# Attention: sums and scores share four pairs of PSUM banks, whole steps of four heads on VectorE, sums four steps behind

### What does this kernel compute?

```python
def polynomial_attention(q, k, v, degree, is_causal):     # degree = 4
    a = jnp.einsum('bhnd,bhmd->bhnm', q, k) ** degree
    if is_causal:
        a = jnp.tril(a)
    denom = jnp.sum(a, axis=-1, keepdims=True)
    return jnp.einsum('bhnm,bhmd->bhnd', a / denom, v)
```

### What was edited?

Four pairs of PSUM banks now form one set. Three of them hold scores; the fourth holds the sums of the chunk at hand, numerators in its first bank and denominators in its second. At each chunk end the scores' pair 0 and the sums' pair change places, so that the next chunk sums into another pair than the one that is being copied. The scores that first use the released pair wait for the copy; the first numerators wait for the square that last read theirs. One ScalarE instruction copies both banks, into one of two buffers. VectorE raises all four heads of a step in one instruction; on the diagonal it raises first and then masks the corner of 128 queries with one multiplication. Off the diagonal, at every third step, ScalarE raises the second half. The sums run four steps behind the scores instead of two, and the squares have eight half buffers instead of four. Reciprocals and surveys of the weights keep their work and move to whole steps.

```diff
-        QBUF, SQBUF, POWBUF, LAG = 2, 4, 12, 5
-        SCOREBUF = 3
-        WEIGH_LAG = 2
+        QBUF = 2
         PAIR = 2
         HALVES = HPG // PAIR
+        SQBUF, POWBUF = 8, 12
+        SCOREBUF = 3
+        WEIGH_LAG = 4
         PIECES = 4
         PIECE = CHUNK // PIECES
-        APART = 3
...
-        squares = [sb(f"squares{i}", [P, PAIR, CHUNK]) for i in range(SQBUF)]
-        powers = [sb(f"powers{i}", [P, PAIR, CHUNK]) for i in range(POWBUF)]
+        squares = sb("squares", [P, SQBUF * PAIR, CHUNK])
+        powers = sb("powers", [P, POWBUF * PAIR, CHUNK])
...
+        totals = [sb(f"totals{i}", [P, 2, CHUNK]) for i in range(2)]
...
-        num = sb("num", [P, CHUNK])
-        den = sb("den", [P, CHUNK])
-        score_ps = [ctx.enter_context(nc.psum_tensor(f"score_ps{i}", [P, PAIR, CHUNK], F32)) for i in range(SCOREBUF)]
-        num_ps = ctx.enter_context(nc.psum_tensor("num_ps", [P, CHUNK], F32))
-        den_ps = ctx.enter_context(nc.psum_tensor("den_ps", [P, CHUNK], F32))
+
+        pair_ps = [ctx.enter_context(nc.psum_tensor(f"pair_ps{i}", [P, PAIR, CHUNK], F32)) for i in range(SCOREBUF + 1)]
...
-        by_act = [u for u in range(U) if u not in diagonals and u % 5 == 4]
-        by_dve = [u for u in range(U) if u not in by_act]
-        AP, DP = len(by_act), len(by_dve)
-
-        def first_query(u):
-
-            j, i = steps[u // HALVES]
+        diagonals = [st for st in range(S) if steps[st][1] >= BPC * steps[st][0]]
+        by_act = [st for st in range(S) if st not in diagonals and steps[st][1] % 3 == 0]
+        AP, DG = len(by_act), len(diagonals)
+
+
+        def swap_after(j):
+
+            u = HALVES * (chunk_end[j] + WEIGH_LAG + 1) + 1
+            return u + -u % SCOREBUF
+
+        def sums_ps(j):
+
+            return pair_ps[SCOREBUF if j % 2 == 0 else 0]
+
+        def score_ps(u):
+
+            if u % SCOREBUF > 0:
+                return pair_ps[u % SCOREBUF]
+            swaps = sum(swap_after(j) - U <= u for j in (NCH - 1,)) + sum(swap_after(j) <= u for j in range(NCH - 1))
+            return sums_ps(swaps)
...
+        def wait_powers(eng, g, st):
+
+            wait(eng, dve_powers, g * S + (st + 1))
+            if st in by_act:
+                wait(eng, act_powers, g * AP + up_to(by_act, st))
+
+        def wait_powers_free(eng, g, st):
+
+            wait(eng, step_used, g * S + (st - POWBUF // HALVES + 1))
+
+        def both(buf, st, count):
+
+            at = HALVES * st % count * PAIR
+            return buf[:, at:at + HPG, :]
+
+        def half(buf, u, count):
+
+            at = u % count * PAIR
+            return buf[:, at:at + PAIR, :]
...
-        SURVEY_AT = (104, 144, 192)
+        SURVEY_AT = (52, 72, 96)
+        NORMAL_AT = [chunk_end[j] + WEIGH_LAG + 2 for j in range(NCH)]
...
-                wait(pe, squares_ready, g * U + (u - SCOREBUF + 1))
+                swapped = [j for j in range(NCH) if u in (swap_after(j), swap_after(j) - U)]
+                if swapped:
+                    wait(pe, totals_taken, (g * NCH if swapped[0] == NCH - 1 else g * NCH + (swapped[0] + 1)))
+                else:
+                    wait(pe, squares_ready, g * U + (u - SCOREBUF + 1))
...
-                    wait(pe, totals_taken, g * NCH + j)
+                    wait(pe, squares_ready, g * U + (swap_after(j - 1) - SCOREBUF + 1 if j > 0 else swap_after(NCH - 1) - U - SCOREBUF + 1))
...
+                wait_powers(pe, g, st)
+                for hh in range(HPG):
+                    mm = pe.matmul(sums_ps(j)[hh * D:(hh + 1) * D, 0, n0:], v_grp[:, i, hh * D:(hh + 1) * D],
+                                   both(powers, st, POWBUF)[:, hh, n0:], start=(i == 0), stop=(st == chunk_end[j]))
...
-                    mm = pe.matmul(den_ps[hh * D:(hh + 1) * D, n0:], ones[:, :], powers[u % POWBUF][:, h, n0:],
-                                   start=(i == 0), stop=(st == chunk_end[j]))
+                    mm = pe.matmul(sums_ps(j)[hh * D:(hh + 1) * D, 1, n0:], ones[:, :],
+                                   both(powers, st, POWBUF)[:, hh, n0:], start=(i == 0), stop=(st == chunk_end[j]))
...
-                wait(act, att_ready, g * NCH + j)
-                act.activation(num[:, :], num_ps[:, :], ACT.Copy)
-                act.activation(den[:, :], den_ps[:, :], ACT.Copy).then_inc(totals_taken, 1)
+                wait(act, att_ready, g * NCH + (j - 1))
+                act.activation(totals[j % 2][:, :, :], sums_ps(j)[:, :, :], ACT.Copy).then_inc(totals_taken, 1)
...
+                    wait_powers(act, g, st - SQBUF // HALVES)
+                    act.activation(half(squares, u, SQBUF)[:, :, n0:], score_ps(u)[:, :, n0:], ACT.Square).then_inc(squares_ready, 1)
+                    if u % HALVES == 0 and st - 1 in by_act:
                         m = u - 1
                         act.wait_ge(squares_ready, g * U + (m + 1))
-                        wait_powers_free(act, g, m)
-                        act.activation(powers[m % POWBUF][:, :, :], squares[m % SQBUF][:, :, :], ACT.Square).then_inc(act_powers, 1)
+                        wait_powers_free(act, g, st - 1)
+                        act.activation(half(powers, m, POWBUF), half(squares, m, SQBUF), ACT.Square).then_inc(act_powers, 1)
...
-            def power_diagonal(g, u):
-
-                corner = slice(first_query(u), first_query(u) + P)
-                after = slice(first_query(u) + P, CHUNK)
-                sq, pw = squares[u % SQBUF], powers[u % POWBUF]
-                dve.wait_ge(squares_ready, g * U + (u + 1))
-                dve.tensor_tensor(sq[:, :, corner], sq[:, :, corner], triangle[:, :].unsqueeze(1).broadcast_to([P, PAIR, P]),
-                                  ALU.mult).then_inc(masked_ready, 1)
-                wait_powers_free(dve, g, u)
-                if after.start < CHUNK:
-                    dve.tensor_tensor(pw[:, :, after], sq[:, :, after], sq[:, :, after], ALU.mult)
-                dve.wait_ge(masked_ready, g * len(diagonals) + (diagonals.index(u) + 1))
-                dve.tensor_tensor(pw[:, :, corner], sq[:, :, corner], sq[:, :, corner], ALU.mult).then_inc(dve_powers, 1)
+            def raise_step(g, st):
+
+                n0 = first_query(st)
+                dve.wait_ge(squares_ready, g * U + (HALVES * st + (1 if st in by_act else HALVES)))
+                wait_powers_free(dve, g, st)
+                if st in by_act:
+                    sq = half(squares, HALVES * st, SQBUF)
+                    dve.tensor_tensor(half(powers, HALVES * st, POWBUF), sq, sq, ALU.mult).then_inc(dve_powers, 1)
+                    return
+                sq, pw = both(squares, st, SQBUF), both(powers, st, POWBUF)
+                op = dve.tensor_tensor(pw[:, :, n0:], sq[:, :, n0:], sq[:, :, n0:], ALU.mult)
+                if st not in diagonals:
+                    op.then_inc(dve_powers, 1)
+                    return
+                op.then_inc(raised, 1)
+                corner = pw[:, :, n0:n0 + P]
+                dve.wait_ge(raised, g * DG + (diagonals.index(st) + 1))
+                dve.tensor_tensor(corner, corner, triangle[:, :].unsqueeze(1).broadcast_to([P, HPG, P]), ALU.mult).then_inc(dve_powers, 1)
 
             def group(g):
-                for u in range(U):
-                    if u in diagonals:
-                        power_diagonal(g, u)
-                    elif u in by_dve:
-                        dve.wait_ge(squares_ready, g * U + (u + 1))
-                        wait_powers_free(dve, g, u)
-                        sq = squares[u % SQBUF][:, :, :]
-                        dve.tensor_tensor(powers[u % POWBUF][:, :, :], sq, sq, ALU.mult).then_inc(dve_powers, 1)
+                for st in range(S):
+                    raise_step(g, st)
                     for j in range(NCH):
-                        after = u - (HALVES * chunk_end[j] + HALVES + LAG)
-                        if after % APART == 0 and 0 <= after // APART < PIECES:
-                            normalise(g, j, after // APART)
-
-                        if 0 <= after + U < PIECES and not is_first(g):
-                            normalise(g - 1, j, after + U)
+                        if 0 <= st - NORMAL_AT[j] < PIECES:
+                            normalise(g, j, st - NORMAL_AT[j])
```

More of the change, by code:

```diff
@@ L562, in attention_phase @@
         squares_ready = sem("squares_ready")
-        masked_ready = sem("masked_ready")
+        raised = sem("raised")
         triangle_full = sem("triangle_full")
@@ L584, in attention_phase, with first_query, up_to @@
         U = HALVES * S
-        diagonals = [u for u in range(U) if steps[u // HALVES][1] >= BPC * steps[u // HALVES][0]]
         chunk_end = [max(st for st in range(S) if steps[st][0] == j) for j in range(NCH)]
         last_use = {max(st for st in range(S) if steps[st][1] == BPC * c + BPC - 1): c for c in range(NCH)}
-        by_act = [u for u in range(U) if u not in diagonals and u % 5 == 4]
-        by_dve = [u for u in range(U) if u not in by_act]
```

(103 more changed lines are left out.)

### Where does the old version spend its time?

One profiled execution on the slowest core, in us unless ns is written; L12 is line 12 of the kernel. 1 busy time (PEld: TensorE's weight loads), 2 busy tenths in 40 slices (PEclk: granted clock), 3 DMA queues, 4 the chain that ended last, 5 costly groups with the idle time before them and its releaser, 6 DMA issues. The chain is left out here.

```text
span 3188.8 us, 64959 instructions
## 1 busy us (share of the span) xinstructions
PE 2936.1 (92%) x25008; PEld 1647.0 (52%) x25008; DVE 2312.2 (73%) x3105; ACT 1731.8 (54%) x2156; POOL 321.1 (10%) x207
## 2 busy tenths in 40 slices
PE   6888969999899998999989998699999999999997
PEld 4777733344456665665656565234444444444443
DVE  4999978987888878888788887576455554545453
ACT  2433447888788887888878887342222222222221
POOL 2767730000000000000000000110000000000000
PEclk8999979999999999999999999799999999999999
DMA  4333342201221012210131100321010101001000
GB/s 147 87 90 90 93 117 58 54 28 28 58 55 38 28 28 62 55 48 15 28 78 38 58 18 8 112 86 36 5 40 1 41 1 40 26 15 40 1 14 14
DMA packets 161860, 149.86 MB, mean 47 GB/s; under 512 B 79649, under 2 KB 128801, under 8 KB 161569
## 3 DMA queue, kind: packets, MB, share of 16 engines
q1 hardware_dynamic: 152288, 112.27, 12.4%
q0 software_dynamic: 9280, 33.56, 3.1%
HBM read 103.84 MB, written 41.94 MB: 46 GB/s over the span
## 5 line engine op out<-in xcount | busy, mean ns | idle before, releaser
L756 ACT ACTIVATE squares<-score_ps 128x1024 f32<-128x1024 f32 (+3 forms) x1152 | 1075.4, 954 | 271.2 <-PE score_ps L688 250.1
L861 DVE TENSOR_TENSOR powers<-squares 128x1024 f32<-128x1024 f32 x708 | 838.8, 1217 | 221.3 <-ACT squares L756 219.4
L709 PE MATMUL num_ps<-powers,v_grp 128*32 128x512 f32 (+3 forms) x4608 | 739.0, 566 | 91.8 <-ACT den L748 59.8
L720 PE MATMUL den_ps<-powers,ones 128*32 128x512 f32 (+3 forms) x4608 | 718.8, 565 | 0.0
L1090 PE MATMUL ring<-hT_mid,w_gate 128*128 128x512 f16 x1536 | 359.6, 385 | 21.7 <-DVE hid L1302 12.4
L1193 ACT ACTIVATE silu<-ring,unscale 128x512 f32<-128x512 f32 x128 | 87.7, 685 | 527.7 <-PE ring L1090 527.7
L688 PE MATMUL score_ps<-q_stack,k_stack 128*32 128x512 f16 (+3 forms) x4096 | 373.8, 359 | 0.0
L1090 PE MATMUL ring<-hT_mid,w_up 128*128 128x512 f16 x1536 | 352.6, 379 | 0.0
L1104 PE MATMUL y_ps<-w_down,kept 128*128 128x512 f16 x1536 | 340.1, 382 | 10.6 <-DVE kept L1342 10.6
L709 PEld LDWEIGHTS num_ps<-powers,v_grp 128*32 128x32 f32 x4608 | 224.6, 110 | 209.7 <-DVE powers L851 62.0
L688 PE MATMUL score_ps<-first_q,k_stack 128*32 128x512 f16 (+3 forms) x3072 | 324.4, 359 | 0.0
(11 more groups left out here) (148 smaller groups left out, 3408.6 us busy)
## 6 DMA issues: line engine op xcount, KB each, us to landing
k_stack<-qk_scr SPq DMA_DIRECT2D x112, 128.0 KB, 4.5
x_in<-in_x SPq DMA_DIRECT2D x32, 256.0 KB, 2.9
v_scr<-v_out SPq DMA_DIRECT2D x32, 256.0 KB, 2.0
qk_scr<-qk_round SPq DMA_DIRECT2D x32, 256.0 KB, 2.6
qk_scr<-qk_rest SPq DMA_DIRECT2D x32, 256.0 KB, 2.8
first_q<-qk_scr SPq DMA_DIRECT2D x64, 128.0 KB, 3.3
v_grp<-v_scr SPq DMA_DIRECT2D x32, 256.0 KB, 4.7
q_stack<-qk_scr SPq DMA_DIRECT2D x64, 128.0 KB, 3.2
```

Source lines behind the costliest of these rows:

```text
L709: mm = pe.matmul(num_ps[hh * D:(hh + 1) * D, n0:], v_grp[:, i, hh * D:(hh + 1) * D], powers[u % POWBUF][:, h, n0:], start=(i == 0), stop=( ...
L720: mm = pe.matmul(den_ps[hh * D:(hh + 1) * D, n0:], ones[:, :], powers[u % POWBUF][:, h, n0:], start=(i == 0), stop=(st == chunk_end[j]))
L756: act.activation(squares[u % SQBUF][:, :, n0:], score_ps[u % SCOREBUF][:, :, n0:], ACT.Square).then_inc(squares_ready, 1)
L861: dve.tensor_tensor(powers[u % POWBUF][:, :, :], sq, sq, ALU.mult).then_inc(dve_powers, 1)
```

### How long did it take before?

| | |
|---|---|
| median of three runs | 3192.18 us |
| profiled execution: its time, its span | 3190.31 us, 3188.8 us |
| granted TensorE clock, mean | 0.967 |
| TensorE (PE) busy | 2936.1 us, 92% |
| VectorE (DVE) busy | 2312.2 us, 73% |
| ScalarE (ACT) busy | 1731.8 us, 54% |
| from 560 to 2000 us (attention, most of it): PE, DVE, ACT busy | 1336.93, 1195.95, 1179.02 us of 1440.00 |

### What was predicted before the run?

In attention TensorE was taken to set the pace, with VectorE close behind. Savings of 60 us (copy's wait) and 30 us (other waits), less 15 us for query loads, gave about 75 us saved: 3117 us, range 3082 to 3150.

### Faster or slower?

Change in run time: -2.5%.

The changed kernel takes 3113.2 us (median of four runs, 3111.77 to 3116.38) against 3192.35 us before (the three runs behind 3192.18 us and one more): 79.2 us less, a ratio of 0.9753 with a 95% interval of 0.9742 to 0.9765. The profiled execution has a span of 3110.2 us and a mean granted TensorE clock of 0.973 (0.967 before). All of it is in the attention: from the start of ScalarE's first square to the start of its last one the trace has 1448.4 us, 1526.4 us before, 78.0 us less.

The account below looks back on a forecast made before the run.

Parts of the forecast that it names:

- Nearly all of the 59.8 us: Chunk ends in attention: TensorE's wait for ScalarE's copy of the totals, about 1.9 us at each of 32, nearly all saved.
- Most of the 32 us: Numerators' other waits, mostly for VectorE's powers: most should go with sums four steps behind and less diagonal work; 30 us summed.
- 2.1 us per chunk: VectorE's diagonal work: estimated to fall from 10.8 to 8.7 us in each of 32 chunks.
- a fixed 0.15 us per instruction: VectorE's square and mask: cost per instruction, about 0.15 us, derived from 0.42 us for 256 elements and 1.22 for 1,024.
- Off the diagonal VectorE's sum stays as it was: Steps off the diagonal: VectorE's total work unchanged, while ScalarE does 160 squarings of squares instead of 188.
- Some 4 us are lost at each of three group starts: Query loads: buffer released two steps later leaves hardly a microsecond for a 4 us load; 15 us charged.
- The thought that VectorE needs that pause to catch up: Group starts: VectorE catches up during the query load's wait, part of which replaces the 3.22 us for powers following there.
- The way to a slower end: Chunk ends: new sums wait 2 us for a square queued behind the copy, query loads cost 7 us each; slower: 0.06.
- The 3205 us named for this end: Whole kernel: time forecast near 3205 us if the swap itself stalls and the query loads cost 7 us each.

### Why was the prediction right, and where its terms were not?

The time was forecast as 3117 us (3082 to 3150) and measured as 3113.2. The sum came that close partly by luck: of its three terms, 60, 30 and -15 us, the runs give 51.1, 43.3 and -15.2, and the first two misses cancel in part. The main cause is what was named: the next chunk's sums no longer wait until ScalarE has copied those of the chunk before. With that one wait put back into the changed kernel it took 3164.3 us, so the wait is worth 51.1 of the 79.2 us (differences between these runs are good to about 3 us). The rest, 28.1 us, is the net of more depth, whole-step instructions and a query load that came onto the path. The terms:

- **"Nearly all of the 59.8 us" of the copy's wait come back.** The size was nearly right (51.1 us), the way it comes about was not. At the chunk ends TensorE still waits 31.0 us (21.3 for the square that last read the new sums' pair of banks, 9.7 for the copy of the old one), because ScalarE reaches the copy behind five squares in a row: the sums of the chunk's last diagonal steps are narrow, TensorE runs through them fast, and ScalarE falls behind. So only about half of the wait as such is gone, 28.6 us of idle time. The other half came from TensorE's clock, of which the sum had no term. With the wait put back there are 28 stalls of 2.0 to 2.5 us at chunk ends; behind 15 of them stand 3.4 us at a granted clock of 0.50, its level of 1.2 GHz, and behind the shorter ones of the changed kernel none. From 480 us on, TensorE was busy at half clock for 63.2 us with the wait and for 11.0 us without it, which is an estimated 26.1 us; with the idle time that makes 54.7 us, some 4 too many. The Trainium skill says the same in kind ("TensorE: Matmul & The Clock Gate", section "Part 1: The HAM clock gate"): the clock is halved or full by how busy the array has lately been; this trace agrees, with its two levels 0.50 and 1.00. The forecast also spread the wait evenly, about 1.9 us at each of 32 ends; the trace has 26 idle waits of 2.3 us on average.
- **"Most of the 32 us" of other waits go, by depth and a lighter diagonal.** This was the mis-sized term: 30 us forecast, 28.1 + 15.2 = 43.3 us by the runs, if the query load's price is added back. The 32 us were read from the idle time of the numerators' matmuls, and that shows only a part of what the diagonal's powers cost: their weight loads waited 59.0 us for them, where the matmuls show 21.6 us of idle time. In the kernel before, sums four steps behind the scores and eight half buffers of squares alone (the reciprocals moved along with them) made TensorE busy for 30.5 us less with the same matmuls; the time fell by only 13.7 us, as the waits for the query load (21.7 us) and for the copy (16.6 us more) came against it. VectorE's lighter diagonal brings 8.7 us, as a run with the old diagonal showed, mostly in the short chunks and at the groups' ends, and on a smaller saving than the forecast's: 2.1 us per chunk was summed from durations, and the starts show 0.7. Neighbouring instructions overlap by 0.08 us of their 0.42, so a fixed 0.15 us per instruction was twice too much. The Trainium skill ("VectorE: DVE Perf Modes", section "The TRN2 errata — SBUF-src ops pay a fixed extra latency per instruction") has (N + 151) / 0.96 ns for the duration of an fp32 addition of two tensors, checked there at 512 and 2,048 elements; the estimate by it for 256 elements is 424 ns. The 0.42 us of this trace's multiplications agree, and it is the step from start to start, 0.34 us, that a sum needs.
- **Off the diagonal VectorE's sum stays as it was.** Right: by the means of its rows it works 8 x 1.217 us in five steps before, 1.95 us a step, and 1.207 + 2 x 2.28 us in three steps after, 1.92 us a step; TensorE's step stayed at 2.58 us.
- **"Some 4 us are lost at each of three group starts", charged 15 us.** Right in mechanism and size: the query buffer is released by the numerators, which now run two steps later, and the scores of the second group's second chunk waited 5.06 us for a load issued 5.2 us ahead of them. With the buffer released earlier the kernel took 3098.0 us, 15.2 us less. The thought that VectorE needs that pause to catch up did not hold here; waits for powers were 5.6 us with and without it.
- **The way to a slower end, the new sums waiting for a square that queues behind the copy.** At a lag of four it does not arise: the square runs ahead of the copy at every chunk end, and 25 waits for it cost 0.85 us each. With the lag cut to two steps it does, with 3.6 to 3.9 us at 12 of 32 chunk ends (45.2 us) and 25.2 us at 16 others, where the square is ahead of the copy; together with waits for powers of 92.8 us, 5.6 us at a lag of four, the kernel took 3290.8 us, more than before the change. What was not forecast is how much hangs on the lag: with two steps, the swap and the whole-step raises lose more than the whole change gains. The 3205 us named for this end do not follow from the forecast's terms: without the 60 us, with the 30 us and with three loads of 7 us they would be 3183 us, and without the 30 us as well 3213 us.

What stays open: the 14.5 us between the kernel with only the depth (3178.8 us) and the changed kernel with the copy's wait back (3164.3 us) hold whole-step raises, the lighter diagonal and one copy instead of two, and only the diagonal's 8.7 us were measured apart, in the kernel without the wait. No run has the swap in the kernel before with nothing else changed, at a lag of two and with VectorE's work by halves, so what the swap is worth without the depth is not shown. The falls of the clock are counted, not explained: of 28 stalls of nearly one length 15 had one.

### What carries over to other kernels?

An engine that another one must drain at a block's end should have a second accumulator to go on with; what that was worth here is the shorter stall (28.6 us) and also the full clock behind it (an estimated 26.1 us), so price a stall by its idle time and by the slow matmuls that follow it. When a consumer is moved further behind its producer, look which buffers are released by the consumer: here the query buffer went with it, and releasing it behind its last read gave 15.2 us more. Coarser instructions need more lag than fine ones, as their latency must fit into it: here raises of 2.29 us made TensorE wait 121 times at a lag of two steps of 2.58 us. And do not read a wait's price from the matmuls' idle rows alone: 30.5 us of what more lag gave back had been counted as busy.

### What was unexpected of the hardware?

A stall of 2.39 us, with TensorE busy for 2.14 of 4.00 us around it, was followed by 3.4 us at half clock, in which a row of numerators took 1.94 us instead of 1.07; one of 1.38 us at the same place was not. But of 28 stalls of 2.0 to 2.5 us in one kernel only 15 had a stretch at half clock behind them. The same 25,008 matmuls were busy for 2936.1 us in one kernel and, with the sums two steps further behind, for 2905.6 us. Two VectorE instructions of 256 elements, each 0.42 us long in the trace, start 0.34 us apart.
